# A graph attention layer: the row maximum as a 97th contraction row, rough products two graphs ahead, and the guard sum from the upper halves of the exponentials

**Trace summary.** One profiled execution on the slowest core, in us unless ns is written; L12 is line 12 of the kernel. 1 busy time (PEld: TensorE's weight loads), 2 busy tenths in 40 slices (PEclk: granted clock), 3 DMA queues, 4 the chain that ended last, 5 costly groups with the idle time before them and its releaser, 6 DMA issues.

```text
span 783.3 us, 20786 instructions
## 1 busy us (share of the span) xinstructions
PE 746.4 (95%) x7732; PEld 554.9 (71%) x7732; DVE 527.4 (67%) x1008; ACT 570.9 (73%) x860; POOL 296.6 (38%) x250
## 2 busy tenths in 40 slices
PE   5789999999999999999988999999999999999998
PEld 4557778777787777877776666667777666666775
DVE  4679998899988999889987544444444444444432
ACT  4678898888988889888896666555556666655553
POOL 1435445755557545575464221221222222121120
PEclk9799999999999999999999999999999999999999
DMA  8442343333333333433220000000000000000000
GB/s 238 106 107 76 104 108 96 99 87 94 107 99 98 85 96 105 103 95 86 65 72 2 1 28 27 27 27 27 27 26 15 19 21 27 27 27 27 27 28 28
DMA packets 61853, 50.12 MB, mean 64 GB/s; under 512 B 9984, under 2 KB 61568, under 8 KB 61824
## 3 DMA queue, kind: packets, MB, share of 16 engines
q1 hardware_dynamic: 60736, 48.67, 22.8%
q10 hardware_dynamic: 1088, 1.05, 0.4%
HBM read 16.13 MB, written 8.39 MB: 31 GB/s over the span
## 4 chain that ended last, share of the span: by engine, by line
PE 90%; DVE 3%; ACT 3%; issue 2%; DMA 1%; SPq 0%; DVEq 0%; ACTq 0%
PE front L624 16%; PE mixed L819 11%; PE back L819 11%; PE logit L624 11%; PE rough L624 10%; PE back L624 5%; PE mixed L624 5%; PE logit L703 4%; PE front L631 3%; PE rough L681 3%; PE logit L699 3%; PE logit L694 3%; PE back L734 2%; PE mixed L723 1%; PE front L644 1%
## 5 line engine op out<-in xcount | busy, mean ns | idle before, releaser
L1101 DVE TENSOR_TENSOR stack<-stack 128x512 f16<-128x512 f32 x128 | 88.2, 690 | 74.4 <-ACT stack L575 74.4
L366 POOL TENSOR_TENSOR scratch<-scratch 128x1024 f16<-128x1024 f32 x48 | 102.2, 2130 | 61.8 <-ACT scratch L482 61.1
L572 ACT ACTIVATE stack<-rough,bias_folded 128x512 f32<-128x512 f32 x64 | 43.7, 683 | 91.2 <-PE rough L624 91.2
L971 DVE TENSOR_TENSOR scratch<-scratch,weight 128x1024 f32<-128x1024 f32 x64 | 83.0, 1297 | 33.7 <-ACT scratch L493 29.8
L819 PE MATMUL mixed<-wf_hi,stack 128*128 128x256 f16 x512 | 87.2, 273 | 0.0
L819 PE MATMUL back<-wf_hi,stack 128*128 128x256 f16 x512 | 86.5, 273 | 0.0
L335 POOL TENSOR_TENSOR minus_mean<-mv,minus_one 128x4 f32<-128x4 f32 x32 | 6.3, 197 | 210.1 <-DVE mv L884 210.1
L482 ACT ACTIVATE scratch<-scratch 128x1024 f16<-128x1024 f32 x64 | 67.6, 1056 | 24.7 <-DVE scratch L971 24.7
L931 DVE TENSOR_TENSOR nT_lo<-front,nT_hi 128x512 f16<-128x512 f32 x64 | 41.1, 683 | 65.5 <-ACT nT_hi L423 65.5
L575 ACT ACTIVATE stack<-stack 128x512 f16<-128x512 f32 x128 | 80.6, 630 | 4.1
L493 ACT ACTIVATE scratch<-logit 128x1024 f32<-128x1024 f32 x64 | 65.5, 1024 | 21.9 <-PE logit L703 21.7
(11 more groups left out here) (135 smaller groups left out, 2101.0 us busy)
## 6 DMA issues: line engine op xcount, KB each, us to landing
stack<-qT SPq DMA_DIRECT2D x192, 64.0 KB, 2.0
stack<-kT SPq DMA_DIRECT2D x192, 64.0 KB, 2.1
hid<-in_x SPq DMA_DIRECT2D x16, 512.0 KB, 3.5
out<-hid SPq DMA_DIRECT2D x32, 256.0 KB, 2.2
adj_sb<-in_adj SPq DMA_DIRECT2D x16, 256.0 KB, 3.1
scratch<-in_L_gnn_Wf SPq DMA_DIRECT2D x2, 1024.0 KB, 8.4
scratch<-in_L_gnn_Wq ACTq DMA_DIRECT2D x1, 256.0 KB, 4.1
scratch<-in_L_gnn_Wk ACTq DMA_DIRECT2D x1, 256.0 KB, 6.1
```

The lines of the kernel that those rows point to most:

```text
L366: pool.tensor_tensor(p_lo[j % 2], p32[j % 2], p_hi[j % 2], ALU.subtract).then_inc(p_lo_ready, 1)
L572: act.activation(h32[:, f % 4, :], hbank[f % 4], ACT.Gelu, bias=bias_folded[:, 4 + f:5 + f], scale=1.0 / WS).then_inc(gelu_done, 1)
L971: dve.tensor_tensor(p32[j % 2].rearrange("p (h q) -> p h q", q=P), e32[j % 2].rearrange("p (h q) -> p h q", q=P), graph(weight[par], j), A ...
L1101: dve.tensor_tensor(h_lo[:, f, :], h32[:, f % 4, :], h_hi[:, f, :], ALU.subtract)\
```

**Old kernel.**

| what | value |
|---|---|
| time, median of 3 runs | 784.53 us (782.66 to 786.05) |
| profiled execution, span | 783.3 us |
| PE busy | 746.4 us, 95% of the span |
| PEld busy | 554.9 us, 71% |
| DVE busy | 527.4 us, 67% |
| ACT busy | 570.9 us, 73% |
| POOL busy | 296.6 us, 38% |
| chain that ended last | PE 90%, DVE 3%, ACT 3%, issue 2%, DMA 1% |
| window 100 to 200 us, PE, DVE, ACT, POOL busy | 97.13, 90.58, 89.60, 56.97 us |
| window 425 to 783 us (feed-forward), PE busy | 353.15 of 358 us |

**Computes.**

```python
normed = _layernorm(hidden, g1, b1)
q, k, v = ...                                   # normed @ W + b, split into 8 heads
logits = jnp.einsum('bhnd,bhmd->bhnm', q, k) / math.sqrt(Hd)
logits = logits + (2.0 * adj - 1.0)
weights = jax.nn.softmax(logits, axis=-1)
weights = weights * (0.25 + 0.75 * adj)
weights = weights / jnp.maximum(weights.sum(axis=-1, keepdims=True), 1e-06)
attended = jnp.einsum('bhnm,bhmd->bhnd', weights, v)
hidden = hidden + attended @ Wo + bo
h2 = _layernorm(hidden, g2, b2)
ff = jax.nn.gelu(h2 @ Wf1 + bf1, approximate=False) @ Wf2 + bf2
return hidden + ff
```

**Patch.** The negated row maximum, divided by 64, becomes row 96 of the stacked q; the stacked k holds 64 in that row, so the logits' own matmul adds it. To get there the maximum (queries on the partitions) is scaled, turned by a 32 x 32 transpose on VectorE, and copied by four DMAs per graph into row 96 (`place_shift`). The rough products run two graphs ahead instead of one. The second exponential is gone: the guard sum reads the upper 16 bits of the float32 exponentials as bfloat16, with constants folded for the cut. One subtraction per unit moves from VectorE to GpSimd.

```diff
+            def place_shift(u, j, par):
+                b = u * U + j
+                sp.wait_ge(shift_turned, b + 1)
+                for g in range(P // 32):
+                    sp.dma_start(stack[ROW:ROW + 1, par, 0, :, :, j * P + 32 * g:j * P + 32 * (g + 1)]
+                                 .rearrange("p c r t -> p (c r) t"),
+                                 shift_rows[j % 2][32 * g:32 * g + H, :]).then_inc(shift_placed[j % 2], 16)
...
+            place_shift(0, 0, 0)
             stack_up(1, 1, 0)
+            place_shift(0, 1, 0)
-            def unit(u, par, load=True, ahead=True):
+            def unit(u, par, load=True, ahead=True, nxt=True):
+                if nxt:
+                    stack_up(u + 1, 1 - par, 1)
+                place_shift(u, 2, par)
                 if ahead:
                     sp.wait_ge(adj_hi_ready, u + 2)
                     load_adj(u + 2)
-                stack_up(u + 1, 1 - par, 1)
                 if load:
                     sp.wait_ge(x_loaded, u * 16 + 48)
                     load_x(u + 3)
+                place_shift(u, 3, par)
+                if nxt:
+                    place_shift(u + 1, 0, 1 - par)
                 if ahead:
                     stack_up(u + 2, par, 0)
+                if nxt:
+                    place_shift(u + 1, 1, 1 - par)
...
# GpSimd, part_of_p: now for graphs 0, 1, 2, 3
-                if j == 3:
-                    pool.wait_ge(p_lo_ready, u * U + 3)
+                part_of_p(u, 2)
                 part_of_p(u, 3)
...
# ScalarE
-                    act.wait_ge(p_ready, b - 1)
+                    act.wait_ge(mixed_done, b - 1)
                 act.activation(e32[s], logit[:, :], ACT.Exp, scale=EXP_SCALE).then_inc(exp_ready, 1)
-            def guard(b, s):
-                if not (isinstance(b, int) and b < 2):
-                    act.wait_ge(mixed_done, b - 1)
-                act.activation(e_guard[s], logit[:, :], ACT.Exp, bias=log_guard[:, :], scale=EXP_SCALE)\
-                    .then_inc(guard_ready, 1)
...
# TensorE, logits
-                    pe.wait_ge(guard_ready, b)
+                    pe.wait_ge(exp_ready, b)
+                pe.wait_ge(shift_placed[j % 2], u * 128 + (j // 2 + 1) * 64)
...
-                        pe.matmul(logit[:, h * P:(h + 1) * P], stack[0:3 * HD, par, 1, c, r, tok],
-                                  stack[0:3 * HD, par, 0, c, r, tok], start=False, stop=False)
-                pe.wait_ge(shift_ready, b + 1)
-                for h in range(H):
-                    mm = pe.matmul(logit[:, h * P:(h + 1) * P], shift[:, h:h + 1].to_broadcast([P, P]),
-                                   ident_bf[:, :], start=False, stop=(h % HC == HC - 1))
+                        mm = pe.matmul(logit[:, h * P:(h + 1) * P], stack[0:ROW + 1, par, 1, c, r, tok],
+                                       stack[0:ROW + 1, par, 0, c, r, tok], start=False, stop=(r == HC - 1))
...
# TensorE, unit: after logits(u, j, par)
-                    if j < U - 1:
-                        rough_logits(u, j + 1, par)
+                    if j < U - 2:
+                        rough_logits(u, j + 2, par)
+                    elif last > 0:
+                        rough_logits(u + 1, j + 2 - U, 1 - par)
...
# VectorE
+            def scale_shift(b):
+                dve.wait_ge(shift_ready, b + 1)
...
+                dve.tensor_scalar(shift_cols[:, 0:H], shift[:, :], 1.0 / ROW_SCALE, None, ALU.mult)\
+                    .then_inc(shift_scaled, 1)
+            def turn_shift(b, s, placed):
+                dve.wait_ge(shift_scaled, b + 1)
+                if placed is not None:
+                    dve.wait_ge(shift_placed[s], placed)
+                dve.transpose(shift_rows[s][:, :], shift_cols[:, :]).then_inc(shift_turned, 1)
...
# VectorE, unit
-                    if last > 0 or j < U - 1:
-                        maximum(b + 1)
+                    ahead = last > 0 or j < U - 2
+                    if ahead:
+                        maximum(b + 2)
                     if before:
                         reciprocal(b - 1)
+                    if ahead:
+                        scale_shift(b + 2)
                     if before:
                         attended(b - 1, (j - 1) % U, None if first else u * 2 - 1 + j // 2)
-                    if j == 2:
-                        part_of_p(b, 0)
+                    if ahead:
+                        turn_shift(b + 2, j % 2, u * 128 + (j // 2 + 1) * 64)
```

More of the change, by code:

```diff
@@ L59, in gnn_layer @@
     EXP_SCALE = 1.0 / (WS * WS)
+    ROW = 3 * HD
+    ROW_SCALE = 64.0
+    GUARD_UNIT = 2.0 ** -20
+    CUT = 2.0 ** -9 / math.log(2.0)
+    KEEP = GUARD_UNIT / GUARD / (1.0 + CUT)
     assert N == P and T == 512 and UNITS % 2 == 0
@@ L85, in gnn_layer @@
         ident = sb("ident", [P, P])
-        ident_bf = sb("ident_bf", [P, P], BF16)
         two_ident = sb("two_ident", [P, P], F16)
         ones_col = sb("ones_col", [P, 2], BF16)
-        log_guard = sb("log_guard", [P, 1])
         minus_one = sb("minus_one", [P, U])
@@ L116, in gnn_layer @@
         v = [(sb(f"v_hi{p}", [P, U, H, VW], F16), sb(f"v_lo{p}", [P, U, H, VW], F16)) for p in range(2)]
-        shift = sb("shift", [P, H], BF16)
+        shift = sb("shift", [P, H])
+        shift_cols = sb("shift_cols", [P, 32], F16)
+        shift_rows = [sb(f"shift_rows{p}", [P, 32], F16) for p in range(2)]
         W1 = H * P
-        scratch = sb("scratch", [P, 7 * W1])
+        scratch = sb("scratch", [P, 6 * W1])
         e32 = [scratch[:, p * W1:(p + 1) * W1] for p in range(2)]
         p32 = [scratch[:, (2 + p) * W1:(3 + p) * W1] for p in range(2)]
-        halves = scratch[:, 4 * W1:7 * W1].bitcast(F16)
+        halves = scratch[:, 4 * W1:6 * W1].bitcast(F16)
         p_hi = [halves[:, p * W1:(p + 1) * W1] for p in range(2)]
         p_lo = [halves[:, (2 + p) * W1:(3 + p) * W1] for p in range(2)]
-        e_guard = [halves[:, (4 + p) * W1:(5 + p) * W1].bitcast(BF16) for p in range(2)]
+        e_cut = [e32[p].bitcast(BF16).rearrange("p (k two) -> p k two", two=2)[:, :, 1] for p in range(2)]
         raw = scratch[:, 0:4 * DC * D].rearrange("p (w c n) -> p w c n", w=4, c=DC)
@@ L193, in gnn_layer @@
         shift_ready = sem("shift_ready")
+        shift_scaled = sem("shift_scaled")
+        shift_turned = sem("shift_turned")
+        shift_placed = [sem(f"shift_placed{p}") for p in range(2)]
+        shift_zero = sem("shift_zero")
         logit_done = sem("logit_done")
@@ L198, in gnn_layer @@
         p_lo_ready = sem("p_lo_ready")
-        guard_ready = sem("guard_ready")
         mixed_done = sem("mixed_done")
@@ L307, in _ @@
             unit(UNITS - 2, 0, load=False, ahead=False)
+            unit(UNITS - 1, 1, load=False, ahead=False, nxt=False)
             def store(w, n):
@@ L440, in adjacency_parts @@
                 act.activation(adjT_hi[:, :], adjT[:, :], ACT.Copy)
-                act.activation(mix[:, :], adjT[:, :], ACT.Identity, bias=quarter[:, :], scale=0.75)\
+                act.activation(mix[:, :], adjT[:, :], ACT.Identity, bias=quarter[:, :], scale=0.75 * KEEP)\
                     .then_inc(mix_ready, 1)
@@ L538, in unit @@
                         normalise(u + 2 if last > 1 else 0, u + 2, (2, 3))
-                    guard(b, j % 2)
                     if j == 1 and last > 0:
@@ L698, in logits @@
                         h = c * HC + r
-                        pe.matmul(logit[:, h * P:(h + 1) * P], stack[0:3 * HD, par, 1, c, r, tok],
-                                  stack[0:3 * HD, par, 0, c, r, tok], start=False, stop=False)
-                pe.wait_ge(shift_ready, b + 1)
-                for h in range(H):
-                    mm = pe.matmul(logit[:, h * P:(h + 1) * P], shift[:, h:h + 1].to_broadcast([P, P]),
-                                   ident_bf[:, :], start=False, stop=(h % HC == HC - 1))
+                        mm = pe.matmul(logit[:, h * P:(h + 1) * P], stack[0:ROW + 1, par, 1, c, r, tok],
+                                       stack[0:ROW + 1, par, 0, c, r, tok], start=False, stop=(r == HC - 1))
                 mm.then_inc(logit_done, 1)
             def mix_values(b, j, par, check_v):
-                pe.wait_ge(guard_ready, b + 1)
                 pe.wait_ge(p_lo_ready, b + 1)
@@ L722, in mix_values @@
                 for h in range(H):
-                    mm = pe.matmul(mixed[:, h * VW + HD + 1:(h + 1) * VW], e_guard[s][:, h * P:(h + 1) * P],
+                    mm = pe.matmul(mixed[:, h * VW + HD + 1:(h + 1) * VW], e_cut[s][:, h * P:(h + 1) * P],
                                    ones_col[:, 0:1], start=True, stop=True)
@@ L760, in _ @@
             rough_logits(0, 0, 0)
+            rough_logits(0, 1, 0)
             pe.wait_ge(w_made, 4)
@@ L782, in unit @@
                         piece(n, buffers, k)
[L783 to L786, removed]
             unit(0, 0, first=True)
@@ L842, in _ @@
             project(B // 2 - 2)
-            pe.wait_ge(guard_ready, B)
```

(25 more changed lines are left out.)

**Forecast.** The prediction took TensorE to bound the attention stage before; after the change, SyncE's copies make a unit about 34.1 us instead of 24.4, 9.7 us more in fifteen units, 145 us: 930 us, range 885 to 975.

**After the run.** The edit cost 36.6% of the run time.

| | before | after |
|---|---|---|
| time, median of 4 runs | 785.29 us | 1073.6 us |
| ratio | | 1.366 (95% interval 1.363 to 1.370) |
| PE busy | 746.4 us, 95% | 809.1 us, 75% |
| DVE busy | 527.4 us, 67% | 583.2 us, 54% |
| ACT busy | 570.9 us, 73% | 517.8 us, 48% |

What follows compares the result with a forecast made beforehand.

Steps and rivals of the forecast that it cites:

- The row copies: SyncE's queue, attention stage: four small DMAs per graph on the path, an estimated 2.2 us (0.63 us each would be 2.5).
- The matmuls and exponentials that the change removes: Attention stage: eight shift matmuls off each graph, 0.45 us of TensorE's chain, unit to 22.6 us; ScalarE loses its second exponential.
- SyncE's queue sets the unit: Attention stage: row copies behind stack copies delay graph 2's logits to 23.3 us after graph 0's; TensorE alone 11.9; slower 0.95.
- the first term: Attention stage: the next unit's q copies start 1.6 us after graph 0's logits.
- The case for the other side: SyncE: small copies issue in almost no time, stack copies no longer occupy it; 29 us saved, 756 us; faster 0.03.
- the place of the rows behind the copies: SyncE's queue: graph 1's row stands behind the next unit's twelve q copies, graph 2's behind the twelve k copies too.
- the steps of graphs 2 and 3: End of a unit, after graph 2's logits may start: 4.3 + 6.5 us, and the next q copies can't start sooner.
- the forecast 34.1: Attention stage: a unit takes about 34.1 us instead of 24.4, 9.7 us more, in fifteen units.
- VectorE trades one subtraction for small instructions: VectorE, attention stage: one subtraction in four graphs traded for a few small instructions; no time given.
- The lower clock: TensorE: its new pauses may lower its granted clock, held by the range's upper end, 975 us; no separate size.

**Why the prediction was wrong.**

**The main cause.** SyncE's run of copy issues came on the path that sets a unit's length. The order two graphs ahead is enough to put it there: with that order alone added to the kernel before, the time rose from 783.1 to 887.3 us, 104 us, and a unit from 24.5 to 31.2 us. Between q's low part and the next unit's first rough products stand 24 copies of 0.64 us, one after the other in one queue, and the rough products are now asked for one step earlier. The row copies lengthen the same run: with the subtraction back on VectorE in both, the time is 897.9 us without them and 1001.4 us with them, 104 us, or 112 us without the 8.6 us by which filling the row delays the start of the kernel without them. The last part is GpSimd's: 1073.6 us against 1001.4 us with its subtraction put back, 72 us. Taken in this order, 104, 112 and 72 us make 288 of the 290 us from 783.1 to 1073.6 us. What the rows would cost with the old order was not measured. The matmuls and exponentials that the change removes hardly show: with the order alone a unit takes 31.2 us, with them gone as well 30.8 us.

**That the kernel would be slower because SyncE's queue sets the unit: right.** The forecast was 1.6 + 7.6 + 2.2 + 7.6 + 2.2 + 2.1 = 23.3 us from graph 0's logits to graph 2's: the start of the q copies, twelve q copies, a row, twelve k copies, a row, the landing. Measured from the first q copy it is 338.38 - 316.00 = 22.4 us in one unit and 22.9 us in the mean of 13, where the sum without its first term gives 21.7; the first term was 1.7 us. The case for the other side, small copies issued in almost no time, did not hold: a row copy of 0.5 KB took 0.69 us of the queue.

**That the place of the rows behind the copies is the cause: only half.** The prediction held that a graph's row comes late because it is issued behind the stack copies. It weighed the row's wait alone and passed over the rough products, which ask for the k copies just after. With no row copies at all the kernel still took 994.9 us, where 875 to 900 us would follow if only the rows' wait went; with the rows issued ahead of the copies it took 1033.1 us, and the wait for rows fell from 132.3 to 12.9 us while 102.2 us of waiting ahead of the rough products stood in its place.

**The step that failed in the sum: 4.3 + 6.5 = 10.8 us for the steps of graphs 2 and 3.** They took 4.6 and 13.0 us in the unit from 316 us and 18.5 us together in the mean of 13 units: 7.7 of the 9.0 us by which a unit of 43.1 us exceeds the forecast 34.1. The prediction said that VectorE trades one subtraction for small instructions, and did not ask what that subtraction, which makes the low part of graph 2's weights, would queue behind on GpSimd; so it put that wait at nothing. Timeline of the changed kernel, all engines:

```profile
344.07 1.02 ACT L519 ACTIVATE scratch<-logit 128x1024 f32<-128x1024 f32 x1 [0.25 <-PE logit L719]
344.99 0.62 ACT L472 ACTIVATE rest_exp<-adj_rest 128x512 f32<-128x512 f32 x1
345.77 1.91 POOL L380 TENSOR_TENSOR weight<-mix,rest_exp 128x512 f32<-128x512 f32 x1 [10.55 <-ACT rest_exp L472]
347.65 2.11 POOL L391 TENSOR_TENSOR scratch<-scratch 128x1024 f16<-128x1024 f32 x1
...
349.81 0.21 PE L643 MATMUL mixed<-v_hi,scratch 128*128 128x33 f16 x1 [5.33 <-POOL scratch L391]
```

GpSimd's program has the next unit's weights ahead of graph 2's subtraction; they need an exponential that ScalarE takes after graph 3's. So graph 2's value matmuls, which TensorE runs in step 3, wait for graph 3's logits, an exponential, another exponential, a product and the subtraction: 5.3 us of idling, although GpSimd had idled 10.55 us before. Behind this pause TensorE's granted clock is 0.50 until 354.2 us. With the subtraction put back on VectorE, steps 2 and 3 took 11.4 us in the mean and the kernel 1001.4 us.

**Smaller terms that were missed.** The row copies take 2.77 us for four, not 2.2, an estimate that no run bears out; twice a unit this is 1.1 us. With the subtraction put back a unit still takes 38.1 us, not 34.1, and its trace shows where the 4.0 us are: the q copies start 3.8 us after graph 0's logits in the mean, not 1.6; the run of issues up to graph 2's logits takes 22.8 us, not 21.7; steps 2 and 3 take 11.4 us, not 10.8. By these times most of the first term is the scaling of the maximum, which the prediction passed over as small: it stands on VectorE ahead of the q low part and took 2.07 us or more there in 11 of 13 units of that kernel, but only 0.17 us there in the changed kernel. The lower clock was named for the upper end of the range; keeping TensorE busy gave back 17 us of 1073.6 and 2.1 us a unit, so it alone would not have carried the time out of the range.

**What to carry to other kernels.**

When work is moved earlier in a pipeline, ask for every input of the moved work when it is made, not only for its output when it is needed: here the earlier product asked for the last of 24 copies. Count the issues in one queue between a producer and its user; here at 0.64 us for 64 KB and 0.69 us for 0.5 KB they are a chain like any other, and reordering them gave back 40 of 288 us and moved the rest of the wait. Before handing an instruction to an engine with idle time, look at what stands ahead of it in that engine's program and what that waits for.

**What the runs showed of the hardware.**

VectorE's scaling of the maximum, 128x8 from float32 to float16 in SBUF, takes 0.17 us by itself, and 1.71 to 2.08 us where it starts while GpSimd is in a subtraction; both end together (timeline of the changed kernel):

```profile
333.10 2.12 POOL L391 TENSOR_TENSOR scratch<-scratch 128x1024 f16<-128x1024 f32 x1 [8.22 <-ACT scratch L508]
333.18 2.07 DVE L984 TENSOR_SCALAR shift_cols<-shift 128x8 f16<-128x8 f32 x1
...
343.01 0.17 DVE L984 TENSOR_SCALAR shift_cols<-shift 128x8 f16<-128x8 f32 x1
```

The Trainium skill, page "SBUF — State Buffer", section "SBUF: two separate sides", says that VectorE and GpSimd share a port pair under an exclusive lock: when a VectorE instruction in a two-port mode and a GpSimd instruction want it, whichever starts first has it for the whole instruction and the other blocks fully. The trace agrees with the blocking: the scaling starts 0.08 us behind the subtraction and ends at 335.25 us, the subtraction at 335.22 us. That the scaling runs in a two-port mode, no run here shows.

A copy of 0.5 KB holds SyncE's queue as long as one of 64 KB: 2.77 us for four, 0.69 us each, against 7.72 us for twelve, 0.64 us each.

After some of its pauses TensorE runs at the lower of its two levels, 1.2 of 2.4 GHz, for a while. After 5.3 us of idling that end at 349.81 us the granted clock is 0.50 until 354.2 us and 0.96 from there to 356 us; matmuls of 512 columns start 0.43 us apart, then 0.22 us. After 7.2 us of idling that end at 327.75 us it is 0.50 until 333.6 us; after 2.2 us of idling that end at 338.38 us it stays at 1.00. Timeline of TensorE, changed kernel:

```profile
353.32 0.63 PE L643 MATMUL front<-nT_hi,wq_lo 128*128 128x512 f16 x1
353.75 0.63 PE L643 MATMUL front<-nT_hi,wq_hi 128*128 128x512 f16 x1
...
354.69 0.38 PE L643 MATMUL front<-nT_hi,wq_hi 128*128 128x512 f16 x1
354.91 0.38 PE L643 MATMUL front<-nT_lo,wq_hi 128*128 128x512 f16 x1
```
